# Decoder layer: the first key pairs evacuated straight from PSUM by two engines, first V and Gram products behind the first scores

### What is the reference?

```python
def attn(x, W_qkv, b_qkv, W_out, b_out):              # 16 heads of 16, windows of 64 tokens
    q, k, v = split(x @ W_qkv + b_qkv)                # in blocks (b, head, window, 64, 16)
    scores = einsum('bhnqd,bhnkd->bhnqk', q, k) * 0.25
    attn = softmax(where(causal, scores, -inf))
    out = einsum('bhnqk,bhnkd->bhnqd', attn, v)
    return out @ W_out + b_out

x = x + attn(layernorm(x), ...)
x = x + retention(layernorm(x), ctx, Wh, ...)         # Q and K share Wh: the kernel forms Wh @ Wh.T (the Gram product)
x = x + moe(layernorm(x), ...)
```

### What does the change do?

- The two halves of the first K product go to two banks (`g_bank[1]`, `o_bank`). VectorE writes `k_two[:, 0]` from the one and ScalarE `k_two[:, 1]` from the other, two operations of 256 columns each, bias and parity in one step; ScalarE takes a new small tile `parity_bias`. The detour by `kT` is gone for chunk 0.
- On TensorE the V product of chunk 0 and the Gram product stand behind the first scores, ahead of the K product of chunk 1. The turn of chunk 1 goes to `c_bank` and no longer follows V.
- ScalarE copies chunk 1's transposed activations (`hT_out(1)`) behind the V product, and the Gram product right behind the first exponentials. VectorE does `hT_split(1)` and `v_out(0)` after the second of the four `soften` steps of chunk 0; they stood ahead of the first.
- GpSimd adds the output bias to chunks 0 and 1 ahead of the split of the weights. The SyncE queue no longer waits for `first_keys`.

The diff, without the declarations of `parity_bias` and its semaphore:

```diff
...
@@ -271,7 +272,6 @@
             sp.wait_ge(pool_const, 2)
             spread_values(0)
             sp.dma_start(w_raw[:, 2 * W2:], weights_in[:, 2 * W2:]).then_inc(ld_w, 16)
-            sp.wait_ge(first_keys, 2)
             spread_keys(1)
             sp.dma_start(v_all[:, :, :, :], ctx_in.rearrange("c p k n -> p c k n")).then_inc(ld_ctx_all, 16)
             spread_values(1)
@@ -346,10 +346,10 @@
                 pool.wait_ge(wag_hi, m + 1)
                 pool.tensor_tensor(wag[1][:, m], raw, wag[0][:, m].bitcast(F32), ALU.subtract).then_inc(wag_lo, 1)
 
+            add_bias(0)
+            add_bias(1)
             split_wag(0)
             split_wag(1)
-            add_bias(0)
-            add_bias(1)
 
             def attention(i):
                 if i == 0:
@@ -505,6 +505,9 @@
 
             def attention(i):
                 exps(i, 0)
+                if i == 0:
+                    act.wait_ge(gram_ps, 1)
+                    act.activation(gram_sb[:, :, :], halves(g_bank[1], KT * P), ACT.Copy).then_inc(gram_sb_done, 1)
                 k_out(i + 1, g_bank[0])
                 exps(i, 1)
                 probsT_out(i, 0)
@@ -516,10 +519,7 @@
                 probsT_out(i, 3)
                 if i + 2 < NC:
                     hT_out(i + 2, u_bank[0])
-                if i == 0:
-                    act.wait_ge(gram_ps, 1)
-                    act.activation(gram_sb[:, :, :], halves(c_bank, KT * P), ACT.Copy).then_inc(gram_sb_done, 1)
-                else:
+                if i > 0:
                     act.wait_ge(x1nT_ps, i)
                     copy_out(u_bank[1], x1nT_of(i - 1)[0], x1nT_hi)
                 lay_mask(i, 2)
@@ -558,12 +558,15 @@
             hT_out(0, g_bank[0])
             wqkv_part(2, ld_wv)
             act.wait_ge(ld_first, 16)
-            k_out(0, g_bank[1])
-            act.wait_ge(k_sb, 1)
-            act.wait_ge(parity_set, 1)
-            act.activation(k_two[:, :, 1, :], kT[:, :, :], ACT.Copy, scale=parity[:, 1:2]).then_inc(first_keys, 1)
+            act.wait_ge(parity_bias_set, 1)
+            act.wait_ge(k_ps, 1)
+            for h in range(2):
+                last = act.activation(k_two[:, 1, h, :], o_bank[:, 0:TOK], ACT.Identity, scale=parity[:, h:h + 1],
+                                      bias=parity_bias[:, h:h + 1])
+            last.then_inc(k_sb, 1)
             q_out(0, g_bank[0])
-            hT_out(1, g_bank[1])
+            act.wait_ge(v_ps, 1)
+            hT_out(1, c_bank)
 
             for i in range(NC - 1):
                 attention(i)
@@ -853,6 +856,10 @@
             def attention(i):
                 for j in range(3):
                     soften(i, j)
+                    if i == 0 and j == 1:
+                        hT_split(1, c_bank)
+                        dve.wait_ge(ld_const, 16)
+                        v_out(0, o_bank)
                 if i == 0:
                     dve.wait_ge(ld_x2, 16)
                     norm1_stats(2)
@@ -892,6 +899,9 @@
             dve.wait_ge(ld_first, 16)
             dve.tensor_reduce(parity[:, :], block_rows.rearrange("p (j h) -> p h j", h=2), AX_X,
                               ALU.add).then_inc(parity_set, 1)
+            dve.wait_ge(parity_set, 1)
+            dve.tensor_scalar(parity_bias[:, :], parity[:, :], bqk_sb[:, KT + 1:KT + 2], None,
+                              ALU.mult).then_inc(parity_bias_set, 1)
             wqkv_part(0, 1, ld_wk)
             norm1(0)
             dve.wait_ge(ld_x1, 16)
@@ -902,12 +912,11 @@
             dve.wait_ge(hT_ps, 1)
             norm1(1)
             dve.wait_ge(ld_first, 16)
-            dve.wait_ge(k_sb, 1)
-            dve.wait_ge(parity_set, 1)
-            dve.tensor_scalar(k_two[:, :, 0, :], kT[:, :, :], parity[:, 0:1], None, ALU.mult).then_inc(first_keys, 1)
-            dve.wait_ge(ld_const, 16)
-            v_out(0, o_bank)
-            hT_split(1, g_bank[1])
+            dve.wait_ge(k_ps, 1)
+            for h in range(2):
+                last = dve.tensor_scalar(k_two[:, 0, h, :], g_bank[1][:, 0:TOK], bqk_sb[:, KT:KT + 1], parity[:, h:h + 1],
+                                         ALU.add, ALU.mult)
+            last.then_inc(first_keys, 1)
             for i in range(NC - 1):
                 attention(i)
 
@@ -1228,7 +1237,8 @@
                     pe.wait_ge(mask_laid, NU * i)
                     pe.wait_ge(kh_dma, 16 * (P // DH) * i)
                 else:
-                    pe.wait_ge(first_keys, 2)
+                    pe.wait_ge(first_keys, 1)
+                    pe.wait_ge(k_sb, 1)
                 pe.wait_ge(q_sb, i + 1)
                 for t in range(TPC):
                     for k in range(KT):
@@ -1331,17 +1341,18 @@
                 scores(i)
                 if i > 1:
                     cross_scores(i - 2)
+                if i == 0:
+                    pe.wait_ge(wqkv_lo, 3)
+                    tokens(both(o_bank), hT, wqkv, D, 2 * D, v_ps)
+                    pe.wait_ge(ld_const, 16)
+                    for h in range(KT):
+                        mm = pe.matmul(g_bank[1][:, h * P:(h + 1) * P], whT_sb[:, h, :], whT_sb[:, h, :],
+                                       start=True, stop=True)
+                    mm.then_inc(gram_ps, 1)
                 pe.wait_ge(hT_hi, i + 2)
                 if 1 < i <= IN_PASS + 1:
                     pe.wait_ge(w_sb, i - 1)
                 features(g_bank[0], wqkv, D, hT, k_ps, (hT_lo, i + 2))
-                if i == 0:
-                    pe.wait_ge(ld_const, 16)
-                    pe.wait_ge(mask_full_sb, 1)
-                    for h in range(KT):
-                        mm = pe.matmul(c_bank[:, h * P:(h + 1) * P], whT_sb[:, h, :], whT_sb[:, h, :],
-                                       start=True, stop=True)
-                    mm.then_inc(gram_ps, 1)
                 if i > 0:
                     pe.wait_ge(wag_lo, 1)
                     pe.wait_ge(attT_hi, i)
@@ -1354,6 +1365,8 @@
                 turn_probs(i, 1)
                 if i > 0:
                     pe.wait_ge(x1_sb, i)
+                else:
+                    pe.wait_ge(gram_sb_done, 1)
                 tokens(both(g_bank[1]), hT, wqkv, D, 2 * D, v_ps)
                 turn_probs(i, 2)
                 turn_probs(i, 3)
@@ -1399,14 +1412,19 @@
             pe.wait_ge(wqkv_hi, 1)
             pe.wait_ge(wqkv_lo, 1)
             pe.wait_ge(hT_hi, 1)
-            features(g_bank[1], wqkv, D, hT, k_ps, (hT_lo, 1))
+            for wn, sn in ((0, 0), (1, 0), (0, 1)):
+                if sn == 1:
+                    pe.wait_ge(hT_lo, 1)
+                for f, bank in enumerate((g_bank[1], o_bank)):
+                    for k in range(KT):
+                        last = pe.matmul(bank[:, 0:TOK], wqkv[wn][:, k, D + f * P:D + (f + 1) * P], hT[sn][:, k, :],
+                                         start=(wn == sn == k == 0), stop=(sn == 1 and k == KT - 1), skip_group_check=True)
+            last.then_inc(k_ps, 1)
             pe.wait_ge(wqkv_lo, 2)
             features(g_bank[0], wqkv, 0, hT, q_ps)
-            pe.wait_ge(wqkv_lo, 3)
-            tokens(both(o_bank), hT, wqkv, D, 2 * D, v_ps)
             pe.wait_ge(hn_sb, 2 * TPC)
-            pe.wait_ge(k_sb, 1)
-            turn(g_bank[1], hn, hT_ps)
+            pe.wait_ge(mask_full_sb, 1)
+            turn(c_bank, hn, hT_ps)
 
             for i in range(NC - 1):
                 attention(i)
```

More of the change, by code:

```diff
@@ L63, in bass_decoder_layer_kernel @@
         parity = sb("parity", [P, 2])
+        parity_bias = sb("parity_bias", [P, 2])
         wqkv_raw = sb("wqkv_raw", [P, KT, 3 * D])
@@ L178, in bass_decoder_layer_kernel @@
             sem, "ld_x0 ld_x1 ld_x2 ld_x ld_ctx_all ld_first ld_wk ld_wq ld_wv ld_mask ld_const ld_wag ld_w".split())
-        zeros_set, small_set, pool_const, first_keys, parity_set, bv_twice = map(
-            sem, "zeros_set small_set pool_const first_keys parity_set bv_twice".split())
+        zeros_set, small_set, pool_const, first_keys, parity_set, parity_bias_set, bv_twice = map(
+            sem, "zeros_set small_set pool_const first_keys parity_set parity_bias_set bv_twice".split())
         wqkv_hi, wqkv_lo, wag_hi, wag_lo, later_hi, later_lo = map(
```

### What did one profiled run look like?

One profiled execution on the slowest core, in us unless ns is written; L12 is line 12 of the kernel. 1 busy time (PEld: TensorE's weight loads), 2 busy tenths in 40 slices (PEclk: granted clock), 3 DMA queues, 4 the chain that ended last, 5 costly groups with the idle time before them and its releaser, 6 DMA issues.

```text
span 206.2 us, 5999 instructions
## 1 busy us (share of the span) xinstructions
PE 198.6 (96%) x2417; PEld 188.5 (91%) x2417; DVE 163.1 (79%) x410; ACT 133.8 (65%) x266; POOL 85.6 (42%) x173
## 2 busy tenths in 40 slices
PE   7799998999999999999999999999999999999993
PEld 5598788999999999999998999999989999999992
DVE  1799598779679797998794994644899999998684
ACT  3557847757857958679588564245898877565520
POOL 3495864091091081373010010104789466663400
PEclk9999999999999999999999999999999999999999
DMA  6976695111111112201211200000000011020113
GB/s 181 384 250 163 182 304 161 37 42 37 38 37 36 41 40 47 60 21 35 54 29 38 46 3 0 3 0 0 0 5 0 0 54 51 3 100 3 52 54 102
DMA packets 14204, 13.89 MB, mean 67 GB/s; under 512 B 1888, under 2 KB 12768, under 8 KB 14048
## 3 DMA queue, kind: packets, MB, share of 16 engines
q1 hardware_dynamic: 13888, 13.39, 22.7%
q10 hardware_dynamic: 288, 0.12, 0.4%
HBM read 7.34 MB, written 2.10 MB: 46 GB/s over the span
## 4 chain that ended last, share of the span: by engine, by line
PE 81%; DVE 10%; ACT 3%; DMA 2%; issue 1%; DVEq 0%; SPq 0%; ACTq 0%
PE g_bank L1214 15%; PE g_bank L1199 11%; PE u_bank L1199 8%; PE u_bank L1248 6%; PE u_bank L1185 6%; PE c_bank L1214 4%; PE c_bank L1296 4%; PE o_bank L1263 4%; PE g_bank L1263 4%; PE u_bank L1239 3%; PE g_bank L1283 2%; DVE probs L812 2%; DVE rowmax L810 2%; PE u_bank L1214 2%; DMA wqkv_raw<-in_w_qkv_dram 2%; PE u_bank L1314 2%
## 5 line engine op out<-in xcount | busy, mean ns | idle before, releaser
L303 POOL TENSOR_TENSOR ve<-mv,ln_eps 128x2 f32<-128x2 f32 x16 | 3.1, 197 | 78.3 <-DVE mv L787 78.3
L493 ACT ACTIVATE probs<-probs 128x512 f32<-128x512 f32 x32 | 20.2, 630 | 17.2 <-DVE probs L812 16.7
L812 DVE TENSOR_TENSOR probs<-u_bank,rowmax 128x512 f32<-128x512 f32 x32 | 22.1, 691 | 1.1
L810 DVE TENSOR_REDUCE rowmax<-u_bank 128x8 f32<-128x512 f32 x32 | 21.6, 676 | 0.9 <-PE u_bank L1239 0.9
L501 ACT ACTIVATE probsT<-u_bank 128x512 f32<-128x512 f32 x32 | 18.5, 596 | 4.7 <-PE u_bank L1248 4.7
L1248 PE MATMUL u_bank<-first_sb,probs 128*128 128x128 f32 x128 | 18.7, 275 | 1.2 <-ACT probs L493 1.2
L1248 PEld LDWEIGHTS u_bank<-first_sb,probs 128*128 128x128 f32 x128 | 14.4, 140 | 2.2 <-ACT probs L493 1.8
L784 DVE BATCH_NORM_STATS2 bn<-x_all 128x6 f32<-128x256 f32 x32 | 12.0, 416 | 4.7 <-DMA x_all<-in_x_dram 4.4
L497 ACT ACTIVATE u_bank<-mask_full 128x512 f32<-128x512 f32 x28 | 15.2, 614 | 0.0
L1199 PE MATMUL g_bank<-hT_hi,wqkv_hi 128*128 128x256 f32 x64 | 11.5, 302 | 0.4 <-ACT hT_hi L470 0.3
L305 POOL TENSOR_TENSOR rs<-ve,minus_half 128x2 f32<-128x2 f32 x16 | 11.2, 698 | 1.3
(11 more groups left out here) (292 smaller groups left out, 618.3 us busy)
## 6 DMA issues: line engine op xcount, KB each, us to landing
v_pairs<-v_tok SPq DMA_DIRECT2D x32, 68.0 KB, 2.3
v_all<-in_ctx_dram SPq DMA_DIRECT2D x1, 2048.0 KB, 11.9
k_two<-kT SPq DMA_DIRECT2D x56, 32.0 KB, 2.0
out_dram<-x_all SPq DMA_DIRECT2D x7, 256.0 KB, 2.2
x_all<-in_x_dram SPq DMA_DIRECT2D x1, 1280.0 KB, 9.9
w_raw<-in_weights_dram SPq DMA_DIRECT2D x1, 1032.0 KB, 5.6
x_all<-in_x_dram SPq DMA_DIRECT2D x3, 256.0 KB, 4.7
wqkv_raw<-in_w_qkv_dram SPq DMA_DIRECT2D x3, 256.0 KB, 4.0
```

The source lines that it names most:

```text
L493: act.activation(p[:, :, :, :], p[:, :, :, :], ACT.Exp, scale=ATT_SCALE).then_inc(exp_sb, 1)
L810: dve.tensor_reduce(rowmax[:, j, :], bank, AX_X, ALU.max).then_inc(max_sb, 1)
L812: dve.tensor_tensor(probs[j][:, :, :, :].rearrange("p u h k -> p (u h) k"), bank, rowmax[:, j, :].unsqueeze(2).broadcast_to([P, TPC * KT * ...
```

### How long did it take before?

| what | before |
|---|---|
| time, median of 3 runs | 208.0 us (207.99 to 208.18) |
| profiled execution: time, span | 208.01 us, 206.2 us |
| busy: PE, DVE, ACT, POOL | 198.6 (96%), 163.1 (79%), 133.8 (65%), 85.6 (42%) us |
| granted TensorE clock | 1.00 of full speed over the span |
| chain that ended last, by engine | PE 81%, DVE 10%, ACT 3%, DMA 2% |
| first scores, second scores start at | 13.61 us, 26.59 us |

### What did the forecast say?

The prediction took TensorE, 96% busy, to bound the kernel. It added 2.6 us for the later second scores to 208.0 us, giving 210.6 us, between 208.8 and 211.8 us.

### What happened to the run time?

The edit cost 1.6% of the run time.

| | before | after |
|---|---|---|
| time, median | 208.03 us (207.99 to 208.18, 4 runs) | 211.44 us (211.05 to 211.66, 4 runs) |
| ratio to before, 95% interval | | 1.0160 (1.0143 to 1.0178) |
| profiled execution: time, span | 208.01, 206.2 us | 211.54, 209.6 us |

Lines from the page of the kernel after; `PEclk` is TensorE's granted clock in 40 slices of the span, in tenths of full speed.

The account below looks back on a forecast made before the run.

Parts of the forecast that it names:

- The main cause: SyncE queue: v_out(0) behind the second softening step delays chunk 1's key copies, turning 1.2 to 2.1 us slack into a wait.
- nothing behind gives the delay back: After the second scores: an engine 96% busy recovers none of their 2.3 to 3.2 us delay.
- The sizes of that chain: SyncE queue: value copies from 18.5 us, key copies from about 22.3, last issued near 26.9, landing at 28.9 to 29.8.
- TensorE's order as a neutral move: TensorE around the first scores: V and Gram products are only moved, done right behind the scores, so that saves little.
- the late keys: Second scores, waiting for chunk 1's key copies: 2.3 to 3.2 us later, entered in the sum as 2.6 us.
- The faster first keys: First scores: keys straight from PSUM start them near 12.95 us, 0.66 us earlier; alone that saves little.

### Why was the prediction right in its cause, and where it was short?

The forecast was 210.6 us, between 208.8 and 211.8, slower with a chance of 0.84; measured were 211.44 us against 208.03, a ratio of 1.016 (1.0143 to 1.0178).

- **The main cause.** The prediction said that the VectorE operation which adds the bias to the first V product (`v_out(0)`), put behind the second softening step, holds up the SyncE queue, which works in order: first come the copies of the values that this operation writes, then a load of weights, then the eight copies of the second chunk's keys. So the last of these would land behind the moment when the second scores could start. That is what happened, and it is the main cause of the loss. The last key copy was issued at 25.96 us instead of 22.5 and landed at 28.5 us instead of 24.5; the second scores, which wait for it, started at 28.62 instead of 26.59. With that one operation moved in the kernel before, and TensorE's order as it was, the time went from 208.08 to 211.69 us. With the copies brought forward in the changed kernel, and TensorE's new order kept, it came down to 209.66 us. The prediction also held that nothing behind gives the delay back: the eighth scores still came 2.78 us late.
- **The sizes of that chain.** It forecast the value copies at 18.5 us, the key copies at 22.3 and the second scores at 28.9 to 29.8, 2.3 to 3.2 us later than before. They came at 18.03, 21.41 and 28.62, 2.03 us later: the first scores started at 12.75 and not 12.95 us, four issues took 2.65 and not 3.09 us, and the split and the bias together were done 1.2 us behind the subtraction and not 1.4. The eight key issues were longer than forecast, 5.72 and not 5.15 us.
- **The step that failed: TensorE's order as a neutral move.** The prediction held that moved products cost nothing, since TensorE does behind the first scores what it skips ahead of them. They stood TensorE still in new places. From its first key product to the last turn of the first stage, the transposition of the attention output right ahead of the second scores, it needed 18.45 us where it had needed 17.47, 1.87 us of it idle after 1.09. The waits that TensorE has in the changed kernel, for the keys (0.25 us), the transposed activations of the second chunk (0.24), their keys' copy from PSUM (0.49) and the last probabilities (0.30), are the places:

```profile
12.75 1.21 PE L1249 MATMUL u_bank<-k_two,qT 32*64 32x128 f32 x64 [0.25 <-DVE k_two L917]
16.24 0.74 PE L1208 MATMUL g_bank<-hT_hi,wqkv_hi 128*128 128x256 f32 x4 [0.24 <-ACT hT_hi L470]
19.06 0.74 PE L1208 MATMUL g_bank<-hT_hi,wqkv_hi 128*128 128x256 f32 x4 [0.49 <-ACT kT L479]
24.20 1.13 PE L1273 MATMUL o_bank<-v_pairs,probsT 128*64 128x34 f32 x32 [0.30 <-ACT probsT L501]
```

  The first scores' lead of 0.86 us had turned into a lag of 0.86 us by the last turn. In the measured time this hid behind the longer wait for the keys; with the copies brought forward the lag was 0.68 us, and there too the last key copy landed later, so no run shows what the lag costs by itself. How much of it is TensorE's order alone stays open: with only the VectorE operation moved, and TensorE's order as it was, the last turn was already 0.50 us late, and no run had the new order alone.
- **A term that was missing: the clock.** While TensorE waited for the keys its granted clock fell from 1.00 to 0.50, from 2.4 to 1.2 GHz, and stayed there from 28.4 to 31.6 us: the second scores took 2.02 us and not 1.21. Ten products of zeros in the wait kept it at 1.00, and the median fell by 0.67 us, from 211.44 to 210.77. The Trainium skill, page "TensorE: Matmul & The Clock Gate", section "Part 1: The HAM clock gate (the "warmup" mystery)", gives 1.2 GHz as the clock of the idle array and 2.4 GHz as that of the busy one; the trace agrees, with 0.50 and 1.00 and nothing that lasted between.
- **Another term that was missing: 0.6 us near the end.** It has nothing to do with keys or copies. The change makes VectorE's program two instructions longer, and in every kernel with a program of that length a gap of 0.20 us or a little more stands between two short aggregations at one place of the program, near 153 us when nothing else is late. The kernel before with two idle VectorE operations, 0.22 us together, added at its start showed the same gap and took 208.69 us, against 208.05 without them, a ratio of 1.0040 (1.0024 to 1.0056). So two VectorE instructions more cost this time; that it is the place of the later instructions in the program, and not the small tiles which came with them, is likely and not shown. The Trainium skill, page "Runtime: NRT & Kernel Launch", section "Instruction fetch mechanics", says that an engine's instructions are fetched in blocks of 256 while it runs; no run here shows whether the gap is such a boundary.
- **What summed to the result.** In the spans: 2.03 us for the late keys, 0.77 for the clock, 0.6 for the late gap, 3.4 in all; the lag at the last turn is hidden in the first. The prediction had 2.6 us for the late keys alone. That forecast was 0.6 us too long and so made up for part of the 1.4 us of the two missing terms: that the time stayed inside the range, near its upper bound, is in part luck.
- **What the parts gave.** The faster first keys brought nothing: with V and Gram back in their old places the first scores started at 13.54 us and not 13.61, as TensorE had been busy without a gap ahead of them. Adding the output bias earlier on GpSimd measured 208.13 us against 208.05, no difference.

### To carry to other kernels

Before an operation is moved back on an engine, follow what waits for its result in every queue that works in order: here 0.69 us of VectorE moved by some 4 us took eight DMA issues of 0.6 us each with it, and a slack of 2.1 us was gone. Ahead of an engine without gaps a faster producer earned nothing here (0.07 us at the first scores), and moving that engine's own products later opened new waits (1.87 us idle after 1.09). A difference of a few tenths of a per cent far from the edit can come from two instructions more: the same number of idle operations in the kernel before is the control to run.

### What did the hardware show that was not expected?

- TensorE's clock fell in a short rest: it did the two halves of the turn at 26.19 and 27.08 us, stood idle from 27.52, and by 28.4 us the granted clock was at 0.50; it was back at 1.00 soon after 31.6 us. In the kernel with early copies, where the same turns were followed by 0.40 us of wait, it stayed at 1.00.
- The eight key copies, 32 KB each, took 1.9 to 4.9 us from issue to landing in these kernels. In the kernel with early copies the last of them, issued at 23.7 us, landed only 3.9 us later, at 27.6, and was the one that TensorE waited for until 27.7 us; why it was slow was not tried.
- Two VectorE instructions more, at 5 us, cost 0.6 us at 153 us and later: VectorE is 0.3 us late behind the gap, the TensorE product that waits for it 0.3 us, and from 157 us on TensorE is 0.5 us late or more.
